# Last mixture layer of an eight-layer network: the shared expert's product placed inside the routing, and another order of the experts' products

## The chip, the cores and the metric

The kernel runs on one Trainium2 chip, on all 8 cores at once. Each core computes the whole network for 4 of the 32 sequences, and no core waits for another. The metric is the device time of the slowest core in microseconds. Before the change it is 512.03 us, the median of three runs (510.63 to 513.22).

## The reference

The reference is a residual stack of eight sublayers over x of 32 sequences x 64 positions x 128 channels: attention, feed-forward, an LSTM with attention, a top-1 mixture of experts, an mLSTM, a quantised feed-forward with a convolution, a sampled attention, and a top-2 mixture of experts. Only the last sublayer is touched by the change:

```python
# _L3_ffn_ref: D 128, H 256, E 8 experts, K 2 of them chosen, and one shared expert (Ws1, Ws2, Ws3)
logits = jnp.einsum('bsd,de->bse', x, Wr) * SCALE
_, idx = jax.lax.top_k(logits + rb, K)
gathered = jnp.take_along_axis(logits, idx, axis=-1)
w = jax.nn.softmax(gathered, axis=-1)
w_full = jnp.sum(jax.nn.one_hot(idx, E, dtype=x.dtype) * w[..., None], axis=-2)
h = jnp.einsum('bsd,edh->bseh', x, W1) * jax.nn.silu(jnp.einsum('bsd,edh->bseh', x, W3))
expert_out = jnp.einsum('bseh,ehd->bsed', h, W2)
out = jnp.einsum('bsed,bse->bsd', expert_out, w_full)
hs = jnp.einsum('bsd,dh->bsh', x, Ws1) * jax.nn.silu(jnp.einsum('bsd,dh->bsh', x, Ws3))
out = out + jnp.einsum('bsh,hd->bsd', hs, Ws2)
# used as: x = x + _L3_ffn_ref(_layernorm(x), ...)
```

## The kernel before

A core holds its activations with the 128 channels on the partitions and its 4 x 64 = 256 tokens as columns. Each engine has a program of its own, written out by hand in the order of its code; semaphores (`wait_ge`, `wait_op`, `then_inc`) join them. Most of the kernel interleaves several sublayers along the 64 steps of the LSTM. The last sublayer stands alone behind the sampled attention: nothing else is left to interleave, so only its own engines' orders matter. It is `last_tensor`, `last_vector` and `last_scalar`, which call `mx_tensor`, `mx_vector` and `mx_scalar` with `second` true; the same three functions also make the second part of the earlier top-1 mixture, with `second` false.

The sublayer computes every expert for every token and weighs the input of the up product by the routing weight. Nine items are worked through: item 0 is the shared expert (weight 1), items 1 to 8 are the routed experts. For each item:

- gate: TensorE multiplies the normalised input `mx_xn` by the gate weights into `GATE_BANK[i % 2]` (two halves of the 256 hidden units; `L988`), and ScalarE takes tanh of half of it into `mx_th` (`L1076`);
- spread: for a routed expert TensorE copies its row of routing weights to all 128 partitions, a bfloat16 matmul with the picking matrix `mx_pick` (`L969`); VectorE multiplies `mx_xn` by it into `mx_xw` ("weigh", `L1029`);
- up: TensorE multiplies `mx_xw` by the up weights (`L997`);
- product: VectorE makes (tanh + 1) x gate (`L1036`), then times up into `mx_hid` (`L1039`); this is the silu product;
- down: TensorE multiplies `mx_hid` by the down weights and accumulates in bank 7 over all items (`L975`).

The fp32 weights and inputs make two matmuls of each product's 128 x 256 half in the trace, so gate, up and down are four matmuls each. Two banks and two buffers of each kind (`ahead` is 2 here) let the next item start before the last one is done.

The routing (`m8_route`) is a chain of some thirty small VectorE operations on 128 x 16 or 128 x 2 elements, each waiting for the one before: logits and bias, `first_best` for the best expert (`m_hot1`), the same again for the second (`m_hot2`), their logits, an exponential on ScalarE, the normalised weights, and three bfloat16 parts of them (`mx_wtok`). TensorE turns those into rows (`L958`), and VectorE copies the rows to `mx_wrow` (`L1052`). `l_fill` issues matmuls of 384 columns whose results nobody reads; they are there to keep TensorE active while it waits (`L808`).

## Time and profile before

| | |
|---|---|
| median of 3 runs | 512.03 us (510.63 to 513.22) |
| the profiled execution | 512.46 us |
| its span, slowest core (core 2) | 510.9 us; the cores lie between 505.5 and 510.9 |
| busy in the span | TensorE 402.8 us (79%), VectorE 275.9 (54%), ScalarE 165.6 (32%), GpSimd 57.4 (11%) |
| chain that ended last | TensorE 49%, VectorE 26%, ScalarE 15%, issue 8%, DMA 2% |
| last sublayer, from its routing matmuls to its last add | 468.4 to 508.8 us |

A span runs from the first to the last instruction of a core; the time of the execution is 1.56 us longer. PE is TensorE (PEld its weight loads), DVE is VectorE, ACT is ScalarE. PEclk is the clock granted to TensorE as a share of its full 2.4 GHz: it is 1.00 or 0.50 at any moment, and a value between them is a mean over a stretch. The busy shares above are means over very different stages, so the rows of the last sublayer alone are what bears on this change.

### The profile page before, as it was taken

What the parts mean: (1) busy time and instruction counts of PE and PEld (TensorE: products, weight loads), DVE (VectorE), ACT (ScalarE), POOL (GpSimd) and SP (SyncE); (2) the same over time, 40 slices, a digit from 0 to 9 for tenths busy, and PEclk for the clock granted to TensorE, in tenths of its full rate; (3) what the DMA queues carried; (4) which work ended last, traced back from release to release, by engine and by line L of the source; (5) the groups of instructions that cost most, each with busy time, mean ns of one, the idle gap of its engine ahead of it and who ended that gap; (6) DMA issues with size and microseconds to landing.
All of it is one profiled execution on the core that took longest, in us unless ns stands there. A gap on an engine that the chain in (4) does not pass through costs nothing.

```text
span 510.9 us, 18284 instructions; the slowest of 8 cores (505.5 to 510.9 us)
## 1 busy us (share of the span) xinstructions
PE 402.8 (79%) x7787; PEld 267.6 (52%) x7787; DVE 275.9 (54%) x1066; ACT 165.6 (32%) x587; POOL 57.4 (11%) x183
## 2 busy tenths in 40 slices
PE   3567978898788888799989888877797646767697
PEld 2455455554445454566665544435676534444475
DVE  2312555556665656667754655664363474474454
ACT  2034343322443332333332322433133432443011
POOL 1630014131111024200020011000000000000000
PEclk9995697857999897989985777995696556777699
DMA  7100233333320000000000000000000000000000
GB/s 230 60 4 1 82 115 109 90 91 96 92 65 3 1 3 4 3 2 3 4 3 3 3 3 1 3 4 0 2 1 1 2 1 0 1 3 2 0 1 11
DMA packets 3825, 14.04 MB, mean 27 GB/s; under 512 B 544, under 2 KB 672, under 8 KB 3488
## 3 DMA queue, kind: packets, MB, share of 16 engines
q1 hardware_dynamic: 3744, 12.87, 8.6%
q8 instruction: 62, 1.02, 0.8%
q14 instruction: 19, 0.16, 0.1%
HBM read 12.73 MB, written 0.13 MB: 25 GB/s over the span
## 4 chain that ended last, share of the span: by engine, by line
PE 49%; DVE 26%; ACT 15%; issue 8%; DMA 2%; POOL 0%; SPq 0%; POOLq 0%; DVEq 0%
PE ps L808 6%; PE ps L814 5%; PE ps L825 4%; PE ps L845 4%; ACT l_p L879 4%; PE ps L293 3%; PE ps L988 3%; DVE l_pt L868 3%; PE ps L997 2%; DVE l_uv L859 2%; ACT l_tt L875 2%; PE ps L975 2%; DVE l_ct L861 2%; DVE l_tt L860 2%; ACT l_tc L877 2%
## 5 line engine op out<-in xcount | busy, mean ns | idle before, releaser
L808 PE MATMUL ps<-l_fill 128*128 128x384 bf16 x229 | 61.2, 389 | 1.8 <-DVE m_l L1244 1.3
L879 ACT ACTIVATE l_p<-ps,l_nmax 128x65 f32<-128x65 f32 x64 | 20.3, 317 | 53.7 <-DVE l_nmax L866 53.5
L825 PE MATMUL ps<-l_cq,l_hm 128*4 128x64 f32 x512 | 20.7, 239 | 20.1 <-DVE l_hm L864 19.7
L859 DVE SCALAR_TENSOR_TENSOR l_uv<-l_tt 128x64 f32<-128x64 f32 x64 | 15.0, 234 | 38.0 <-ACT l_tt L875 37.8
L808 PEld LDWEIGHTS ps<-l_fill 128*128 128x128 bf16 x229 | 21.4, 110 | 22.8 <-issue 15.2
L882 ACT ACTIVATE l_y<-ps,l_rcp 128x32 f32<-128x32 f32 x64 | 18.4, 288 | 41.6 <-PE ps L845 39.9
L875 ACT ACTIVATE l_tt<-ps 128x96 f32<-128x96 f32 x64 | 16.1, 251 | 48.5 <-PE ps L814 48.0
L800 PE MATMUL ps<-pack_lstm,xn 128*4 128x128 f32 x512 | 30.2, 314 | 1.2 <-DVE xn L182 1.2
L814 PE MATMUL ps<-pack_lstm,l_attn 128*4 128x128 f32 x504 | 28.8, 306 | 2.5 <-DVE l_attn L871 1.5
L830 PE MATMUL ps<-pack_lstm,l_hm 128*32 128x128 f32 x512 | 30.4, 312 | 0.3 <-issue 0.3
L835 PE MATMUL ps<-pack_lstm,l_hm 128*4 128x128 f32 x504 | 29.2, 307 | 0.0
L867 DVE TENSOR_TENSOR l_ch<-l_cw,ps 128x256 f32<-128x256 f32 x64 | 27.0, 422 | 4.1 <-PE ps L830 4.1
L877 ACT ACTIVATE l_tc<-l_ct 128x4 f32<-128x4 f32 x64 | 13.1, 205 | 45.2 <-DVE l_ct L861 45.2
L866 DVE TENSOR_REDUCE l_nmax<-ps 128x1 f32<-128x65 f32 x64 | 14.4, 225 | 23.0 <-PE ps L825 22.4
L871 DVE STREAM_TRANSPOSE l_attn<-l_y 128x32 f32<-128x32 f32 x64 | 13.5, 211 | 21.4 <-ACT l_y L882 20.6
L177 DVE RECIPROCAL ln_r<-ln_r 128x124 f32<-128x124 f32 (+3 forms) x9 | 9.3, 1031 | 28.4 <-ACT ln_r L174 28.4
L845 PE MATMUL ps<-l_ch,l_pt 128*4 128x32 f32 x1024 | 20.6, 201 | 4.9 <-DVE l_pt L868 0.4
...
L838 PE MATMUL ps<-l_sum,pack_lstm 128*4 128x1 f32 x512 | 13.8, 165 | 11.3 <-ACT l_p L879 11.2
L825 PEld LDWEIGHTS ps<-l_cq,l_hm 128*4 128x4 f32 x512 | 7.0, 84 | 29.2 <-DVE l_hm L864 28.5
L838 PEld LDWEIGHTS ps<-l_sum,pack_lstm 128*4 128x4 f32 x512 | 7.3, 85 | 27.8 <-ACT l_p L879 25.7
L1076 ACT ACTIVATE mx_th<-ps 128x248 f32<-128x248 f32 (+1 forms) x18 | 8.8, 487 | 39.8 <-PE ps L988 39.5
...
## 6 DMA issues: line engine op xcount, KB each, us to landing
...
```

Source lines behind the costliest of these rows:

```text
L800: nc.tensor.matmul(g[32 * j:32 * j + B], xn[:, t:TOK:T], w_x[:, j, :], start=True, stop=False)
L808: nc.tensor.matmul(ps[:, SC, 128:128 + FILL], l_fill16[:, 0:128], l_fill16[:, 0:FILL], start=True, stop=True)
L814: mm = nc.tensor.matmul(g[32 * j:32 * j + B], l_attn[:, t - 1, 0:B], w_a[:, j, :], start=False, stop=True)
L825: mm = nc.tensor.matmul(score[32 * j:32 * j + B, 0:T], l_hm[:, cut(j, B)], l_cq[:, cut(j, T)], start=False, stop=True)
L830: mm = nc.tensor.matmul(hpart[t % 2][32 * b:32 * b + 32], l_h[:, b:b + 1].broadcast_to([128, 32]), v["wout_h"], start=True, stop=True)
L835: nc.tensor.matmul(g[32 * j:32 * j + B], l_h, w_h[:, j, :], start=False, stop=False)
L845: mm = nc.tensor.matmul(ctxt[t % 2][32 * j:32 * j + B], l_pt[:, 32 * k:32 * k + B], l_ch[:, k, cut(j, 32)], start=k == 0, stop=k == 1)
L859: nc.vector.scalar_tensor_tensor(l_uv[:, :, :], l_tt[:, 0:2, :], 1.0, l_tt[:, 2:5:2, :], ALU.add, ALU.mult).wait_op(l_tanh_ready, t + 1, G ...
L867: nc.vector.tensor_tensor(l_ch[:, :, :], l_cw[:, :, :], spread(hpart[t % 2], 1, 2), ALU.add).wait_op(l_hp_ready, t + 1, GE).then_inc(l_ch_ ...
L875: nc.scalar.activation(l_tt[:, 0:3, :].rearrange("p a b -> p (a b)"), gates_of(t)[:, 0:96], ACT.Tanh, scale=0.5).wait_op(l_gates_ready, t ...
L877: nc.scalar.activation(l_tc[:, :], l_ct[:, 0:B], ACT.Tanh, scale=0.5).wait_op(l_ct_ready, t + 1, GE).then_inc(l_tc_ready, 1)
L879: nc.scalar.activation(l_p[:, :], score, ACT.Exp, bias=l_nmax[:, :], accum_out=l_sum[:, :]).wait_op(l_max_ready, t + 1, GE).then_inc(l_exp ...
```

## The change

The last sublayer gets functions of its own, `m8_tensor`, `m8_vector` and `m8_scalar`, without the slots of the shared functions; the latter lose their branches for `second`. The amount of work is the same: 36 gate, 36 up and 36 down matmuls, 8 spreads, the same VectorE and ScalarE operations, and 12 filling matmuls (before 6 + 4 + 2, now 2 + 2 + 6 + 2). What changes is the order:

- VectorE makes the shared expert's product (both operations) behind the choice of the best expert, in the middle of the routing, instead of behind the copy of the weight rows.
- TensorE issues gate 1 right behind up 0, then down 0 and gate 2, all before the turn of the weights.
- Spreads 0 and 1 stand together behind the turn, in two banks.
- From then on up of the next item stands ahead of down of this one; gate is one item further ahead. In each round: up(i+1), spread, gate(i+2), down(i).
- VectorE's product of item i is made between weigh(i+1) and the final multiplication (`hidden`), and the wait for an earlier down is moved from the product to that final multiplication.
- ScalarE takes tanh of gate 1 ahead of the routing's exponential.

```diff
...
+        LAST_UP, LAST_SPREAD, LAST_N = (UP_BANK, 0), (LNB, 1), 2
...
+            def gate(i):
+                if i >= 2:
+                    pe.wait_ge(mx_product, n + i - 1)
+                for k in range(KH):
+                    mm = nc.tensor.matmul(ps[:, GATE_BANK[i % 2], cut(k, cols)], m8_weight("gate", i, k), mx_xn[:, :], start=True, stop=True)
+                mm.then_inc(mx_gate_ready, 1)
+
+            def up(i):
+                if i >= 2:
+                    pe.wait_ge(mx_hid_ready, n + i - 1)
+                for k in range(KH):
+                    mm = nc.tensor.matmul(ps[:, LAST_UP[i % 2], cut(k, cols)], m8_weight("up", i, k), mx_xw[i % 2][:, :], start=True, stop=True)
+                    if k == 0:
+                        mm.wait_op(mx_xw_ready, n + i + 1, GE)
+                mm.then_inc(mx_up_ready, 1)
...
+            def spread_weight(e):
+                if e == 0:
+                    pe.wait_ge(mx_wrow_ready, LAST_N + 1)
+                if e >= 2:
+                    pe.wait_ge(mx_xw_ready, n + e)
+                nc.tensor.matmul(ps[:, LAST_SPREAD[e % 2], 0:cols], mx_pick[PICK_PARTS][:, e, :], mx_wrow[0:rows, 0:cols], start=True, stop=True).then_inc(mx_spread, 1)
+
+            gate(0)
+            up(0)
+            gate(1)
+            l_fill(2)
+            down(0)
+            gate(2)
+            l_fill(2)
+            pe.wait_ge(m_shifted, 1)
+            l_fill(6)
+            pe.wait_ge(mx_weights, LAST_N + 1)
+            for i in range(PAIRS):
+                mm = nc.tensor.matmul(ps[0:rows, LNB, 64 + NB * i:64 + NB * i + NB], mx_wtok[:, i, :], mx_ident[:, :], start=True, stop=True)
+            mm.then_inc(mx_turned, 1)
+            l_fill(2)
+            spread_weight(0)
+            spread_weight(1)
+            up(1)
+            for i in range(1, len(ITEMS)):
+                if i + 1 < len(ITEMS):
+                    up(i + 1)
+                if i + 2 < len(ITEMS):
+                    spread_weight(i + 1)
+                    gate(i + 2)
+                down(i)
...
+            def product(i):
+                th = mx_th[i % 2][:, 0:KH * cols]
+                nc.vector.scalar_tensor_tensor(th, th, 1.0, ps[:, GATE_BANK[i % 2], 0:KH * cols], ALU.add,
+                                               ALU.mult).wait_op(mx_tanh_ready, n + i + 1, GE).then_inc(mx_product, 1)
+
+            def hidden(i):
+                if i >= 2:
+                    dve.wait_ge(mx_down, n + i - 1)
+                dve.wait_ge(mx_product, n + i + 1)
+                nc.vector.tensor_tensor(mx_hid[i % 2][:, 0:KH * cols], mx_th[i % 2][:, 0:KH * cols], ps[:, LAST_UP[i % 2], 0:KH * cols],
+                                        ALU.mult).wait_op(mx_up_ready, n + i + 1, GE).then_inc(mx_hid_ready, 1)
+
+            weigh(0)
+            dve.wait_ge(mx_routed, LAST_N + 1)
+            for stage in m8_route(0, dve, ps[:, LNB, 0:PAIRS * E].rearrange("p (j e) -> p j e", e=E), PAIRS, NB, LAST_N):
+                if stage == M8_CHOSEN:
+                    product(0)
+                    hidden(0)
+            dve.wait_ge(mx_turned, LAST_N + 1)
+            nc.vector.tensor_copy(mx_wrow[0:rows, 0:cols], ps[0:rows, LNB, 64:64 + cols]).then_inc(mx_wrow_ready, 1)
+            product(1)
+            weigh(1)
+            for i in range(1, len(ITEMS)):
+                if i + 1 < len(ITEMS):
+                    weigh(i + 1)
+                if i > 1:
+                    product(i)
+                hidden(i)
...
+        def m8_scalar(act):
+            n, cols = 9 * LAST_N, TOK
+            for i in range(len(ITEMS)):
+                if i >= 2:
+                    act.wait_ge(mx_hid_ready, n + i - 1)
+                nc.scalar.activation(mx_th[i % 2][:, 0:KH * cols], ps[:, GATE_BANK[i % 2], 0:KH * cols], ACT.Tanh,
+                                     scale=0.5).wait_op(mx_gate_ready, n + i + 1, GE).then_inc(mx_tanh_ready, 1)
+                if i == 1:
+                    nc.scalar.activation(m_l[:, :, :], m_l[:, :, :], ACT.Exp).wait_op(m_shifted, 1, GE).then_inc(m_exp_ready, 1)
...
             step(first_best(dve, here(m_biased), best, here(m_hot1), here(m_cand), tiles_, size))
+            yield M8_CHOSEN
             step(nc.vector.scalar_tensor_tensor(here(m_biased), here(m_hot1), -BIG, here(m_biased), ALU.mult, ALU.add))
...
-            yield from mx_tensor(pe, ROUTE8, 1, True)
+            m8_tensor(pe)
...
```

On TensorE, from the gate product of the shared expert to the first routed products, this stands in a row before:

```order
L988 MATMUL ps<-mx_xn,pack_moe 128x256 x2
L997 MATMUL ps<-mx_xw,pack_moe 128x256 [waits mx_xw_ready]
L997 MATMUL ps<-mx_xw,pack_moe 128x256
L808 MATMUL ps<-l_fill 128x384 x6
L808 MATMUL ps<-l_fill 128x384 [waits m_shifted]
L808 MATMUL ps<-l_fill 128x384 x3
L958 MATMUL ps<-mx_ident,mx_wtok 24x128 [waits mx_weights]
L958 MATMUL ps<-mx_ident,mx_wtok 24x128
L975 MATMUL ps<-mx_hid,pack_moe 128x256 [waits mx_hid_ready]
L975 MATMUL ps<-mx_hid,pack_moe 128x256
L808 MATMUL ps<-l_fill 128x384 x2
L969 MATMUL ps<-mx_wrow,mx_pick 128x256 [waits mx_wrow_ready]
L988 MATMUL ps<-mx_xn,pack_moe 128x256 x2
```

and this now (L1077 is gate, L1084 up, L1091 down, L1102 spread, L1115 the turn, L808 a filling matmul):

```order
L1077 MATMUL ps<-mx_xn,pack_moe 128x256 x2
L1084 MATMUL ps<-mx_xw,pack_moe 128x256 [waits mx_xw_ready]
L1084 MATMUL ps<-mx_xw,pack_moe 128x256
L1077 MATMUL ps<-mx_xn,pack_moe 128x256 x2
L808 MATMUL ps<-l_fill 128x384 x2
L1091 MATMUL ps<-mx_hid,pack_moe 128x256 [waits mx_hid_ready]
L1091 MATMUL ps<-mx_hid,pack_moe 128x256
L1077 MATMUL ps<-mx_xn,pack_moe 128x256 [waits mx_product]
L1077 MATMUL ps<-mx_xn,pack_moe 128x256
L808 MATMUL ps<-l_fill 128x384 x2
L808 MATMUL ps<-l_fill 128x384 [waits m_shifted]
L808 MATMUL ps<-l_fill 128x384 x5
```

```order
L1115 MATMUL ps<-mx_ident,mx_wtok 24x128 [waits mx_weights]
L1115 MATMUL ps<-mx_ident,mx_wtok 24x128
L808 MATMUL ps<-l_fill 128x384 x2
L1102 MATMUL ps<-mx_wrow,mx_pick 128x256 [waits mx_wrow_ready]
L1102 MATMUL ps<-mx_wrow,mx_pick 128x256
L1084 MATMUL ps<-mx_xw,pack_moe 128x256 [waits mx_xw_ready]
L1084 MATMUL ps<-mx_xw,pack_moe 128x256
L1084 MATMUL ps<-mx_xw,pack_moe 128x256 [waits mx_hid_ready,mx_xw_ready]
L1084 MATMUL ps<-mx_xw,pack_moe 128x256
```

Gate 1, down 0 and gate 2 have moved from behind the turn to ahead of it, and nothing but two fills, two spreads and the ups stands between the turn and the rounds.

A round of the routed experts on TensorE before, gate, spread, up, down:

```order
L988 MATMUL ps<-mx_xn,pack_moe 128x256 [waits mx_product]
L988 MATMUL ps<-mx_xn,pack_moe 128x256
L969 MATMUL ps<-mx_wrow,mx_pick 128x256 [waits mx_xw_ready]
L997 MATMUL ps<-mx_xw,pack_moe 128x256 [waits mx_hid_ready,mx_xw_ready]
L997 MATMUL ps<-mx_xw,pack_moe 128x256
L975 MATMUL ps<-mx_hid,pack_moe 128x256 [waits mx_hid_ready]
L975 MATMUL ps<-mx_hid,pack_moe 128x256
```

and now, up, spread, gate, down:

```order
L1084 MATMUL ps<-mx_xw,pack_moe 128x256 [waits mx_hid_ready,mx_xw_ready]
L1084 MATMUL ps<-mx_xw,pack_moe 128x256
L1102 MATMUL ps<-mx_wrow,mx_pick 128x256 [waits mx_xw_ready]
L1077 MATMUL ps<-mx_xn,pack_moe 128x256 [waits mx_product]
L1077 MATMUL ps<-mx_xn,pack_moe 128x256
L1091 MATMUL ps<-mx_hid,pack_moe 128x256 [waits mx_hid_ready]
L1091 MATMUL ps<-mx_hid,pack_moe 128x256
```

The members of a round are the same; up has moved ahead of the spread and the gate, and its item is now one ahead of that of down.

On VectorE, around the choice of the best expert, before:

```order
L1220 TENSOR_REDUCE m_best<-m_cand 128x2 [waits v_step]
L1221 TENSOR_TENSOR m_hot<-m_cand,m_best 128x16 [waits v_step]
L1237 SCALAR_TENSOR_TENSOR m_biased<-m_hot,m_biased 128x16 [waits v_step]
L1217 TENSOR_REDUCE m_best<-m_biased 128x2 [waits v_step]
L1218 TENSOR_TENSOR m_cand<-m_biased,m_best 128x16 [waits v_step]
```

and now (L1145 and L1152 are the product's two operations):

```order
L1322 TENSOR_REDUCE m_best<-m_cand 128x2 [waits v_step]
L1323 TENSOR_TENSOR m_hot<-m_cand,m_best 128x16 [waits v_step]
L1145 SCALAR_TENSOR_TENSOR mx_th<-mx_th,ps 128x512 [waits mx_tanh_ready]
L1152 TENSOR_TENSOR mx_hid<-mx_th,ps 128x512 [waits mx_product,mx_up_ready]
L1340 SCALAR_TENSOR_TENSOR m_biased<-m_hot,m_biased 128x16 [waits v_step]
L1319 TENSOR_REDUCE m_best<-m_biased 128x2 [waits v_step]
```

The two operations of 128 x 512 of the shared expert now stand between the first and the second choice.

On VectorE, behind the end of the routing, before:

```order
L1255 CAST mx_wtok<-m_w 128x2x8 [waits v_step]
L1052 CAST mx_wrow<-ps 24x256 [waits mx_turned]
L1036 SCALAR_TENSOR_TENSOR mx_th<-mx_th,ps 128x512 [waits mx_tanh_ready]
L1039 TENSOR_TENSOR mx_hid<-mx_th,ps 128x512 [waits mx_product,mx_up_ready]
L1029 SCALAR_TENSOR_TENSOR mx_xw<-ps,mx_xn 128x256 [waits mx_spread]
L1029 SCALAR_TENSOR_TENSOR mx_xw<-ps,mx_xn 128x256 [waits mx_up_ready,mx_spread]
L1036 SCALAR_TENSOR_TENSOR mx_th<-mx_th,ps 128x512 [waits mx_tanh_ready]
L1039 TENSOR_TENSOR mx_hid<-mx_th,ps 128x512 [waits mx_product,mx_up_ready]
```

and now (L1162 copies the weight rows, L1140 is weigh):

```order
L1358 CAST mx_wtok<-m_w 128x2x8 [waits v_step]
L1162 CAST mx_wrow<-ps 24x256 [waits mx_turned]
L1145 SCALAR_TENSOR_TENSOR mx_th<-mx_th,ps 128x512 [waits mx_tanh_ready]
L1140 SCALAR_TENSOR_TENSOR mx_xw<-ps,mx_xn 128x256 [waits mx_spread]
L1140 SCALAR_TENSOR_TENSOR mx_xw<-ps,mx_xn 128x256 [waits mx_up_ready,mx_spread]
L1152 TENSOR_TENSOR mx_hid<-mx_th,ps 128x512 [waits mx_product,mx_up_ready]
L1140 SCALAR_TENSOR_TENSOR mx_xw<-ps,mx_xn 128x256 [waits mx_up_ready,mx_spread]
```

Behind the copy only the first operation of item 1's product stands ahead of the first weigh, where both operations of item 0's product stood.

## Rows read from the trace of the kernel before

**Rows 1.** Spans and mean granted clock of two of the cores.
```profile
core 2: 510.9 us, clock 0.810
...
core 7: 505.5 us, clock 0.828
```
**Rows 2.** Stretches, core 2: us; PE, PEld, DVE, ACT, POOL busy; PEclk; DMA; GB/s.
```profile
468.40:475.40 7.00, 4.20 (x22) 2.79 (x22) 5.35 (x31) 0.80 (x2) 0.00 (x0) 1.00 0.00 1
475.40:479.00 3.60, 1.51 (x5) 1.18 (x6) 1.69 (x3) 0.00 (x0) 0.00 (x0) 0.69 0.00 0
479.00:487.07 8.07, 8.07 (x19) 4.41 (x19) 2.13 (x4) 0.79 (x2) 0.00 (x0) 0.50 0.00 0
487.07:508.30 21.23, 20.70 (x90) 15.83 (x89) 12.05 (x20) 3.98 (x7) 0.00 (x0) 1.00 0.01 1
```
**Rows 3.** Timeline, core 2, routing: start, duration, engine, line, output<-inputs, idle before.
```profile
468.87 1.11 PE L988 MATMUL ps<-mx_xn,pack_moe 128*128 128x256 f32 x4
...
469.82 1.03 PE L997 MATMUL ps<-mx_xw,pack_moe 128*128 128x256 f32 x4
...
470.02 0.60 ACT L1076 ACTIVATE mx_th<-ps 128x512 f32<-128x512 f32 x1 [2.67 <-PE ps L988]
...
470.37 0.17 DVE L1221 TENSOR_TENSOR m_hot<-m_cand,m_best 128x16 f32<-128x16 f32 x1
...
470.57 0.17 DVE L1237 SCALAR_TENSOR_TENSOR m_biased<-m_hot,m_biased 128x16 f32<-128x16 f32 x1
470.68 1.14 PE L808 MATMUL ps<-l_fill 128*128 128x384 bf16 x6
...
473.15 0.81 PE L808 MATMUL ps<-l_fill 128*128 128x384 bf16 x4 [1.33 <-DVE m_l L1244]
...
475.22 0.17 DVE L1255 CAST mx_wtok<-m_w 128x16 bf16<-128x16 f32 x1
...
475.54 0.27 PE L958 MATMUL ps<-mx_ident,mx_wtok 128*24 128x128 bf16 x2 [1.58 <-DVE mx_wtok L1255]
475.92 0.41 DVE L1052 CAST mx_wrow<-ps 24x256 bf16<-24x256 f32 x1 [0.52 <-PE ps L958]
476.25 0.67 DVE L1036 SCALAR_TENSOR_TENSOR mx_th<-mx_th,ps 128x512 f32<-128x512 f32 x1
477.02 0.69 DVE L1039 TENSOR_TENSOR mx_hid<-mx_th,ps 128x512 f32<-128x512 f32 x1
...
477.77 2.07 PE L975 MATMUL ps<-mx_hid,pack_moe 128*128 128x256 f32 x4 [1.96 <-DVE mx_hid L1039]
```
**Rows 4.** Timeline, core 2, one round of the routed experts.
```profile
490.07 1.13 PE L997 MATMUL ps<-mx_xw,pack_moe 128*128 128x256 f32 x4
...
491.04 1.03 PE L975 MATMUL ps<-mx_hid,pack_moe 128*128 128x256 f32 x4
...
491.90 1.03 PE L988 MATMUL ps<-mx_xn,pack_moe 128*128 128x256 f32 x4
...
492.86 0.28 PE L969 MATMUL ps<-mx_wrow,mx_pick 24*128 24x256 bf16 x1
...
493.07 1.13 PE L997 MATMUL ps<-mx_xw,pack_moe 128*128 128x256 f32 x4
493.17 0.43 DVE L1029 SCALAR_TENSOR_TENSOR mx_xw<-ps,mx_xn 128x256 f32<-128x256 f32 x1 [1.10 <-PE ps L969]
```
**Rows 5.** Timeline, core 2, the end of the last sublayer.
```profile
507.12 1.13 PE L975 MATMUL ps<-mx_hid,pack_moe 128*128 128x256 f32 x4 [0.47 <-DVE mx_hid L1039]
508.35 0.42 DVE L1066 TENSOR_TENSOR pack_first<-ps,pack_first 128x256 f32<-128x256 f32 x1 [1.29 <-PE ps L975]
```
**Rows 6.** One microsecond behind the routing, core 2, columns as in rows 2.
```profile
476.00:477.00 1.00, 0.00 (x0) 0.00 (x0) 0.92 (x2) 0.00 (x0) 0.00 (x0) 0.88 0.00 0
```
**Rows 7.** Timeline, core 7, entry of the last sublayer.
```profile
466.17 0.18 DVE L1221 TENSOR_TENSOR m_hot<-m_cand,m_best 128x16 f32<-128x16 f32 x1
...
466.51 1.72 PE L997 MATMUL ps<-mx_xw,pack_moe 128*128 128x256 f32 x4
```

More of the change, by code:

```diff
@@ L963, in spread_weight @@
                 if e == 0:
-                    if second and c == 1:
-                        l_fill(2)
                     pe.wait_ge(mx_wrow_ready, n + 1)
-                if e >= ahead:
-                    pe.wait_ge(mx_xw_ready, 9 * n + 2 + e - ahead)
-                nc.tensor.matmul(ps[:, spread_bank[e % ahead], 0:cols], mx_pick[parts][:, e, :], mx_wrow[0:parts * E, 0:cols],
+                if e >= 1:
+                    pe.wait_ge(mx_xw_ready, 9 * n + 1 + e)
+                nc.tensor.matmul(ps[:, LNB, 0:cols], mx_pick[1][:, e, :], mx_wrow[0:E, 0:cols],
                                  start=True, stop=True).then_inc(mx_spread, 1)
@@ L979, in down @@
                 mm.then_inc(mx_down, 1)
-            q = h + ROUTE if second else h + 1
+            q = h + 1
             for i, e in enumerate(ITEMS):
@@ L1010, in mx_tensor, with mx_vector @@
             down(len(ITEMS) - 1)
[L1012 to L1015 removed]
+        def mx_vector(dve, h, c, route):
+            tiles_, size, n = mx_sizes(c)
             cols = tiles_ * size
[L1017 to L1019 removed]
+            have(dve, "moe1")
+            nln = ln_index(c, 0)
             dve.wait_ge(ln_done, nln + 1)
@@ new lines, in m8_tensor, with down @@
+        def m8_tensor(pe):
+            n, cols, rows = 9 * LAST_N, TOK, PICK_PARTS * E
+            have(pe, "moe2")
+            pe.wait_ge(mx_picked, 2)
+            pe.wait_ge(ln_done, LN_MIX8 + 1)
+            for i in range(PAIRS):
+                mm = nc.tensor.matmul(ps[:, LNB, cut(i, E)], mx_xn[:, cut(i, NB)], v["router2"], start=True, stop=True)
+            mm.then_inc(mx_routed, 1)
+            def gate(i):
[12 more added lines that the diff above has]
+                mm.then_inc(mx_up_ready, 1)
+            def down(i):
+                for k in range(KH):
+                    mm = nc.tensor.matmul(ps[:, MIX_OUT, 0:cols], m8_weight("down", i, k), mx_hid[i % 2][:, cut(k, cols)], start=i == 0 and k == 0,
+                                          stop=i == len(ITEMS) - 1 and k == KH - 1)
+                    if k == 0:
+                        mm.wait_op(mx_hid_ready, n + i + 1, GE)
+                mm.then_inc(mx_down, 1)
+            def spread_weight(e):
[14 more added lines that the diff above has]
+            pe.wait_ge(mx_weights, LAST_N + 1)
+            for i in range(PAIRS):
+                mm = nc.tensor.matmul(ps[0:rows, LNB, 64 + NB * i:64 + NB * i + NB], mx_wtok[:, i, :], mx_ident[:, :], start=True, stop=True)
[11 more added lines that the diff above has]
+                down(i)
@@ new lines, in m8_vector, with weigh @@
+        def m8_vector(dve):
+            n, cols, rows = 9 * LAST_N, TOK, PICK_PARTS * E
+            have(dve, "moe2")
+            dve.wait_ge(ln_done, LN_MIX8 + 1)
+            def weigh(i):
+                if i >= 2:
+                    dve.wait_ge(mx_up_ready, n + i - 1)
+                if i == 0:
+                    nc.vector.tensor_scalar(mx_xw[0][:, :], mx_xn[:, :], 0.5, None, ALU.mult).then_inc(mx_xw_ready, 1)
+                else:
+                    nc.vector.scalar_tensor_tensor(mx_xw[i % 2][:, :], ps[:, LAST_SPREAD[ITEMS[i] % 2], 0:cols], 0.5, mx_xn[:, :],
+                                                   ALU.mult, ALU.mult).wait_op(mx_spread, 8 * LAST_N + i, GE).then_inc(mx_xw_ready, 1)
+            def product(i):
[12 more added lines that the diff above has]
+                if stage == M8_CHOSEN:
+                    product(0)
+                    hidden(0)
[9 more added lines that the diff above has]
+                hidden(i)
+            dve.wait_ge(mx_down, n + 9)
+            nc.vector.tensor_tensor(x_bt[:, :, :], ps[:, MIX_OUT, 0:cols].rearrange("p (b t) -> p b t", b=B), x_bt[:, :, :], ALU.add).then_inc(x_done, 1)
```

89 lines of the change are left out of this document (34 added, 55 removed).

## The prediction

> **What bounds the kernel now.** I read the spans of the cores first, then the chain of waits, then the last sublayer by stretches and its timeline. Core 2 sets the time; core 7 runs 5.4 us shorter [rows 1]. The last sublayer stands alone at the end of each core's program, so whatever it gets shorter comes off the span one for one: no other work is behind it. The reader is to see three parts in the stretches [rows 2]. From 468.4 to 475.4 VectorE's routing chain sets the pace, while TensorE has 4.2 us of work in 7.0 us, some of it fills. From 475.4 to 479.0 TensorE is busy 1.5 us of 3.6. From 479.0 on TensorE is busy all the time, first at half the clock (0.50 until 487.07), then at full clock.
>
> The timeline of the routing shows why. After the last routing cast (475.22) come the turn (475.54), the copy of the rows (475.92), then both operations of the shared expert's product (476.25 and 477.02), and only then down 0 at 477.77, though tanh of the shared gate had been there since 470.62 [rows 3]. TensorE idles 1.33, 1.58 and 1.96 us in three places around this [rows 3], the granted clock falls at about 476.8 (a mean of 0.88 over the microsecond from 476, so 0.24 us of it at half) [rows 6], and it is back at 487.07 [rows 2]. In this low stretch down 0, gate 1, up 1 and gate 2 are made: down 0 takes 2.07 us [rows 3] against 1.03 at full clock [rows 4].
>
> **The change, part by part.**
>
> *The shared product inside the routing.* The choice of the best expert ends at 470.54, tanh at 470.62 [rows 3]. So the first operation starts at about 470.65 and takes 0.67; the second starts 0.10 behind its end (as 476.25 + 0.67 = 476.92 to 477.02) and takes 0.69, which gives 472.11 [rows 3]. Up 0 must be there: it starts at 469.82 and is done by 471 [rows 3]. The next routing step starts at 472.14 instead of 470.57, a delay of 1.57 us of the whole chain behind it. This is a cost on the path. The last cast then ends at 475.39 + 1.57 = 476.96.
>
> *Gate 1, down 0, gate 2 on TensorE.* These take 0.86 us each at full clock (491.04 to 491.90) [rows 4]. Gate 1 follows up 0 from 470.68, down 0 waits for the product at 472.11, gate 2 ends at about 473.9, two fills follow. The routing's exponential is asked for when the four fills of 473.15 are released, 1.57 later than now, at about 474.6, and tanh of gate 1 is done by 472.5, so ScalarE delays nothing. These three cost nothing: the routing chain hides them, where before they stood behind it. Were that cover gone they would cost 2.6 us.
>
> *From the weights to the first routed up.* The turn starts 0.15 behind the cast (475.39 to 475.54), the copy 0.38 behind that, and it takes 0.41 [rows 3]: 477.11, 477.49, 477.90. The first operation of product 1 starts 0.08 before the copy's record ends (476.25 against 476.33) and takes 0.67 [rows 3]: 478.49. The two spreads start 0.15 behind the copy, at 478.05, and a spread is ready for VectorE after 0.31 (492.86 to 493.17) [rows 4], which is before 478.49. Weigh 1 takes 0.43 [rows 4], from 478.51 to 478.94; up 1 starts 0.06 later (as down 0 at 477.77 behind 477.71) [rows 3]: 479.00. The product operation ahead of weigh 1 thus costs 0.15 us over the spread, counted here.
>
> *The rounds.* A round of up, down, gate and spread takes 493.07 − 490.07 = 3.00 us: three groups of 0.86, and 0.42 for a spread with what it loses on both sides [rows 4]. The new round has the same members and I take the same 3.00. Nothing in it should wait: weigh of the coming up is made a round earlier, VectorE needs 0.43 + 0.67 + 0.69 = 1.8 us of the 3.0, and hidden i is ready about 2 us before down i. The order of the trace doesn't show a gate behind a spread; up behind a spread takes 1.13, up to 0.10 over a group without one (1.03) [rows 4]. Bounds are therefore 0.10 less and 0.10 more for each of six rounds, 0.6 either way; I take 0, the value of the nearest row.
>
> *The sum at full clock.* Up 1 starts at 479.00 and takes 0.86; six rounds of 3.00 are 18.00; up 8 starts at 497.86. It is ready 1.15 later (as gate 0 at 468.87 is for tanh at 470.02) [rows 3], at 499.01; hidden 8 takes 0.69, down 8 starts at 499.76, which is behind the end of down 7 (497.86 + 1.72 = 499.58). The last add starts 1.23 behind it (507.12 to 508.35) [rows 5], at 500.99, where it starts at 508.35 now. The change is −7.36 us. On the profiled execution's own time of 512.46 us (span 510.9) that is 505.1 us; the median before lies 0.43 lower, so I forecast 504.7 us.
>
> *The clock.* Of these 7.4 us about half comes from the clock: of the time from 477.77 to 487.07 that TensorE worked at half clock, 9.3 us, half is lost [rows 2, 3]. The forecast takes it that the clock isn't lowered in the new order. What speaks for it: the long idle stretches shrink. Gate 1, down 0 and gate 2 fill the part before 473.9, six fills stand at 474.7 to 475.8; what is left are about 1.3 us ahead of the turn and 0.55 us between spreads and up 1, against 1.33, 1.58 and 1.96 now [rows 3]. What speaks against: the trace has no such stretch at either level, so the price is bounded from both sides. The least is nothing; the most is that it falls at 476.8 and comes back at 487.07 as now, which leaves 8.1 us of work from 479.0 at half clock, 4.0 us lost. I take nothing, since the work added before the fall is more than what stood there before.
>
> The clock of before falls although no idle stretch around it is longer than 1.96 us [rows 3, 6]. The Trainium skill (TensorE: Matmul & The Clock Gate, "HAM oscillation — how this bites in real kernels") tells of a clock that is lost across waits of 3 to 5 us for a DMA. By that alone this clock would not have fallen; it did, so short idle stretches in a row are enough here, and the rule can't vouch for the new order either, whose stretches are short too. That raises the chance of the first rival below and leaves the sum as it is.
>
> **The rivals.**
>
> 1. *The clock falls all the same, in the routing or at the handover.* For it: TensorE in the new order still has no more than fills, turn and spreads between 474 and 479, and a core whose program stands elsewhere to the clock's changes may meet them worse. Against it: more work than before. With half of the low work of the bound above (4 us of it) 2.0 us go: 506.7 us; with all, 508.7 us. I call it 507.0.
>
> 2. *A core enters the sublayer at low clock.* On core 7 up 0 starts 0.16 us behind the end of the choice (466.35) and lasts until 468.23, at half clock [rows 7]; there VectorE in the new order would wait for it in the middle of the routing, and the chain resumes at about 468.25 + 0.05 + 0.69 + 0.03 = 469.0 instead of 466.38 (466.35 + 0.03): a delay of 2.6 us in place of 1.57. Core 7 has 5.4 us to spare [rows 1]; if it happens on the slowest core, 1.0 us of the gain goes: 505.7 us.
>
> 3. *The new order doesn't do what it says:* the rounds bind on VectorE or on ready signals, since up now stands ahead. If each of the six rounds took a full ready signal more (1.15 us), the gain would shrink to 0.5: 511.5 us. Against it: 1.2 us of slack on VectorE in each round.
>
> 4. *Slower than before: the clock stays low through the routed experts.* Work at half clock costs half of its time. From 479.0 on, the 7.4 us are used up when the clock stays low for 14.7 us, to beyond 493.7; low to the end it would cost 22 us, 519 to 527 us in all. I price it at 516. Against it: with TensorE busy without a gap the clock came back after 9.3 us [rows 2, 3], and the new rounds are as dense.
>
> **How the numbers follow.** Forecast (504.7, its own range 503.4 to 505.8): 0.60. Rival 1: 0.24. Rival 2: 0.07. Rival 3: 0.05. Rival 4: 0.04. Between the three runs before lie 2.6 us. The range from 503.2 to 508.7 leaves out rivals 3 and 4 and little of the rest. About 0.5% (2.6 us) is what a measurement of this kernel can tell from no change: faster by more means below 509.5, which the forecast and rivals 1 and 2 give, 0.91, and a part of rival 3 if its waits are smaller, 0.01: 0.92 in all. Within 0.5% is the rest of rival 3, 0.04. Slower is rival 4, 0.04.
>
> **What would show it.** In the changed kernel's timeline: two VectorE operations of 0.67 and 0.69 us between the two choices, and a gap of 1.57 us there; down 0 and gate 2 over before the exponential; up 1 1.9 us behind the turn's start (479.00 − 477.11); rounds of 3.00 us with VectorE ready early; a granted clock of 1.00 from the routing matmuls to the last down; and the last add 32.1 us behind the start of gate 0 (500.99 − 468.87) instead of 39.5 (508.35 − 468.87). The forecast is wrong if the clock shows 0.50 behind the turn, if up 1 starts more than 2.5 us behind the turn, or if a round is longer than 3.1 us.

## The result

| | before | changed |
|---|---|---|
| median, first session (6 runs each) | 511.70 us (510.63 to 513.22) | 504.94 us (503.25 to 506.17) |
| ratio of the changed to the one before | | 0.9863, 95% interval 0.9842 to 0.9885 |
| profiled execution | 512.46 us, span 510.9 us (core 2) | 504.77 us, span 503.2 us (core 0) |
| first routing matmul to last add, the core that sets the time | 39.92 us | 32.34 us |

The changed kernel is 6.8 us faster by the medians, 7.7 us by the profiled executions. The forecast was 504.7 us. In two later sessions, beside new runs of the kernel before, the ratio was 0.9842 (0.9805 to 0.9879) and 0.9837 (0.9809 to 0.9866).

The measure that the rest of the text uses is the **length of the last sublayer** on a core: from the start of its first routing matmul (4 x 128x8) to the start of the last add. On cores whose clock changes at the same places of the program it repeats to 0.1 us, while the whole time hangs on how early the slowest of eight cores gets there. In the profile before, the cores reach that matmul between 463.8 and 468.4 us, in the profile after between 461.1 and 468.4; the part ahead of it is the same program. Seven cores of the profile before have lengths of 39.87 to 40.00 us, core 7 has 39.18. After the change seven have 32.34 or 32.35 us and core 3 has 34.10. The recorded expectations below say "from gate 0"; their 39.9 and 32.3 us are the lengths from the routing matmul, and gate 0 starts 0.44 us behind it (39.5 and 31.9 us from there). In the comparisons below all lengths are from the routing matmul.

The spans of three cores in the profile after:

```profile
core 0: 503.2 us, clock 0.837
...
core 2: 496.7 us, clock 0.859
core 3: 497.8 us, clock 0.849
```

Core 2 set the time before [rows 1] and is now among the first; core 0 is last because its entry is late, not because its last sublayer is long.

Core 0's last sublayer by stretches (columns as in rows 2):

```profile
468.36:476.90 8.54, 7.05 (x34) 4.99 (x34) 6.65 (x33) 1.89 (x4) 0.00 (x0) 1.00 0.00 1
476.90:478.74 1.84, 1.08 (x7) 0.36 (x7) 1.40 (x4) 0.00 (x0) 0.00 (x0) 1.00 0.00 0
478.74:500.70 21.96, 21.89 (x94) 16.60 (x94) 12.48 (x22) 3.58 (x6) 0.00 (x0) 1.00 0.00 1
```

Against [rows 2] TensorE's work in the routing has risen from 4.20 us in 7.0 to 7.05 in 8.5. The second stretch, from just ahead of the turn to the first routed up, is 1.84 us. The 8 us at half clock (0.50) are gone: the granted clock is 1.00 in all three stretches, the full 2.4 GHz.

The same stage in core 0's timeline:

```profile
468.39 0.58 PE L1070 MATMUL ps<-pack_moe,mx_xn 128*128 128x8 f32 x4 [0.79 <-DVE mx_xn L182]
...
470.33 0.17 DVE L1323 TENSOR_TENSOR m_hot<-m_cand,m_best 128x16 f32<-128x16 f32 x1
...
470.61 0.69 DVE L1145 SCALAR_TENSOR_TENSOR mx_th<-mx_th,ps 128x512 f32<-128x512 f32 x1
...
471.40 0.69 DVE L1152 TENSOR_TENSOR mx_hid<-mx_th,ps 128x512 f32<-128x512 f32 x1
...
472.00 0.17 DVE L1340 SCALAR_TENSOR_TENSOR m_biased<-m_hot,m_biased 128x16 f32<-128x16 f32 x1
...
472.14 1.13 PE L1091 MATMUL ps<-mx_hid,pack_moe 128*128 128x256 f32 x4
...
473.11 1.03 PE L1077 MATMUL ps<-mx_xn,pack_moe 128*128 128x256 f32 x4
...
474.46 0.20 ACT L1182 ACTIVATE m_l<-m_l 128x4 f32<-128x4 f32 x1 [2.16 <-DVE m_l L1347]
...
476.64 0.17 DVE L1358 CAST mx_wtok<-m_w 128x16 bf16<-128x16 f32 x1
...
476.96 0.27 PE L1115 MATMUL ps<-mx_ident,mx_wtok 128*24 128x128 bf16 x2 [1.25 <-DVE mx_wtok L1358]
...
477.34 0.41 DVE L1162 CAST mx_wrow<-ps 24x256 bf16<-24x256 f32 x1 [0.52 <-PE ps L1115]
477.68 0.67 DVE L1145 SCALAR_TENSOR_TENSOR mx_th<-mx_th,ps 128x512 f32<-128x512 f32 x1
...
478.28 0.74 DVE L1140 SCALAR_TENSOR_TENSOR mx_xw<-ps,mx_xn 128x256 f32<-128x256 f32 x2
...
478.74 1.99 PE L1084 MATMUL ps<-mx_xw,pack_moe 128*128 128x256 f32 x8 [0.46 <-DVE mx_xw L1140]
```

Against [rows 3]: both operations of the shared product (L1145, L1152) stand behind the choice of the best expert, and the next step of the routing (L1340) starts at 472.00. Down 0 (L1091) and gate 2 (L1077) run while the routing goes on, and gate 2 is over before the routing's exponential (474.46). Behind the copy of the rows (477.34) only 0.94 us pass until weigh 1, and up 1 starts at 478.74.

A round in the same timeline, and the end:

```profile
483.66 0.28 PE L1102 MATMUL ps<-mx_wrow,mx_pick 24*128 24x256 bf16 x1
483.87 0.73 PEld L1077 LDWEIGHTS ps<-mx_xn,pack_moe 128*128 128x128 f32 x4
483.87 1.13 PE L1077 MATMUL ps<-mx_xn,pack_moe 128*128 128x256 f32 x4
...
484.62 0.84 PEld L1091 LDWEIGHTS ps<-mx_hid,pack_moe 128*128 128x128 f32 x4
484.84 1.03 PE L1091 MATMUL ps<-mx_hid,pack_moe 128*128 128x256 f32 x4
...
486.66 0.28 PE L1102 MATMUL ps<-mx_wrow,mx_pick 24*128 24x256 bf16 x1
...
500.73 0.42 DVE L1172 TENSOR_TENSOR pack_first<-ps,pack_first 128x256 f32<-128x256 f32 x1 [1.29 <-PE ps L1091]
```

From spread to spread 3.00 us (483.66 to 486.66), as in [rows 4], in the order spread, gate, down, up (the up between 484.84 and 486.66 isn't shown). PEld rows are weight loads.

### The profile page after: what moved, and what is told of

The parts are those of the page before. It is cut to its first block, busy times and chain, and to the rows that moved or that the text cites. A ratio compares the mean times of both kernels' runs of the same rounds, so it can differ in the third digit from the quotient of the medians.

```text
span 503.2 us, 18284 instructions; the slowest of 8 cores (496.7 to 503.2 us)
## 1 busy us (share of the span) xinstructions
PE 388.9 (77%) x7787; PEld 261.7 (52%) x7787; DVE 276.9 (55%) x1066; ACT 165.6 (33%) x587; POOL 57.8 (11%) x183
## 3 DMA queue, kind: packets, MB, share of 16 engines
q8 instruction: 62, 1.02, 0.8%
## 4 chain that ended last, share of the span: by engine, by line
PE 46%; DVE 27%; ACT 16%; issue 9%; DMA 2%; POOL 0%; SPq 0%; POOLq 0%; DVEq 0%
PE ps L814 5%; PE ps L825 4%; PE ps L808 4%; ACT l_p L879 4%; PE ps L845 4%; DVE l_uv L859 3%; DVE l_pt L868 3%; ACT l_tt L875 3%; DVE l_ct L861 2%; ACT l_tc L877 2%; DVE l_nmax L866 2%; DVE l_tt L860 2%; PE ps L293 2%; DVE l_hm L864 2%; ACT L174 2%
## 5 line engine op out<-in xcount | busy, mean ns | idle before, releaser
L808 PE MATMUL ps<-l_fill 128*128 128x384 bf16 x229 | 56.6, 365 | 1.3 <-ACT ln_r L174 0.8
L859 DVE SCALAR_TENSOR_TENSOR l_uv<-l_tt 128x64 f32<-128x64 f32 x64 | 17.5, 274 | 37.2 <-ACT l_tt L875 37.2
L808 PEld LDWEIGHTS ps<-l_fill 128*128 128x128 bf16 x229 | 20.4, 106 | 19.9 <-issue 11.8
L800 PE MATMUL ps<-pack_lstm,xn 128*4 128x128 f32 x512 | 28.8, 300 | 1.2 <-DVE xn L182 1.2
L830 PE MATMUL ps<-pack_lstm,l_hm 128*32 128x128 f32 x512 | 29.2, 301 | 0.0
L835 PE MATMUL ps<-pack_lstm,l_hm 128*4 128x128 f32 x504 | 27.8, 294 | 0.0
L1973 ACT ACTIVATE shared<-ps,pack_mid 128x512 f32<-128x512 f32 x20 | 13.4, 686 | 12.7 <-PE ps L1867 12.4
```

What stands on the lines that cost most here:

```text
L800: nc.tensor.matmul(g[32 * j:32 * j + B], xn[:, t:TOK:T], w_x[:, j, :], start=True, stop=False)
L808: nc.tensor.matmul(ps[:, SC, 128:128 + FILL], l_fill16[:, 0:128], l_fill16[:, 0:FILL], start=True, stop=True)
L830: mm = nc.tensor.matmul(hpart[t % 2][32 * b:32 * b + 32], l_h[:, b:b + 1].broadcast_to([128, 32]), v["wout_h"], start=True, stop=True)
L835: nc.tensor.matmul(g[32 * j:32 * j + B], l_h, w_h[:, j, :], start=False, stop=False)
L859: nc.vector.scalar_tensor_tensor(l_uv[:, :, :], l_tt[:, 0:2, :], 1.0, l_tt[:, 2:5:2, :], ALU.add, ALU.mult).wait_op(l_tanh_ready, t + 1, G ...
```

## The experiments

All kernels below compute the whole network. The lengths are those of one profiled execution each, on eight cores.

### Where the gain comes from: the clock or the order

**e1.** The kernel before, with more filling matmuls in its last sublayer alone:

```diff
 def turn():
-    l_fill(6)
+    l_fill(12)
     pe.wait_ge(m_shifted, 1)
-    l_fill(4)
+    l_fill(12)
...
     turn()
+    l_fill(9)
     down(0)
```

> The kernel before, with 33 filling matmuls in the last sublayer's routing instead of 10 (12 ahead of the shifted logits, 12 behind, 9 between the turn and down 0). Measured by the last sublayer's length on a core, from the start of gate 0 to the start of the last add: 39.9 us in the kernel before, 32.3 us in the changed one. Theory A (about half of the gain is the clock): the clock stays at 1.00, and of the 9.3 us at half clock 4.65 are saved: 35.3 us. Theory B (the gain is the new order's, the clock only goes along): no more than 0.5 us saved, 39.4 to 39.9 us.

Measured: 35.63 us on all eight cores (506.43 us, one run, beside 512.11 us for the kernel before). Two stretches of core 4 (columns as in rows 2), and down 0 in its timeline:

```profile
467.10:476.50 9.40, 8.37 (x48) 5.08 (x48) 6.77 (x33) 0.80 (x2) 0.00 (x0) 1.00 0.00 1
476.50:503.00 26.50, 25.31 (x110) 18.73 (x108) 14.78 (x25) 4.78 (x8) 0.00 (x0) 1.00 0.00 1
```
```profile
476.11 1.13 PE L975 MATMUL ps<-mx_hid,pack_moe 128*128 128x256 f32 x4 [0.39 <-DVE mx_hid L1041]
```

The granted clock is 1.00 throughout, and down 0 takes 1.13 us where it took 2.07 [rows 3]. The added fills delay nothing: from the routing matmul to down 0 it is 9.35 us, before 9.34. Theory A holds: with no change of the order, holding the clock saves 39.92 − 35.63 = 4.29 us, and with the clock held the new order is worth the other 35.63 − 32.34 = 3.29 us. I had reckoned 4.65 for the clock, since the 9.3 us at half clock include the waits in them.

**e2.** The changed kernel without its 12 fills:

```diff
 gate(1)
-l_fill(2)
 down(0)
 gate(2)
-l_fill(2)
-pe.wait_ge(m_shifted, 1)
-l_fill(6)
 pe.wait_ge(mx_weights, LAST_N + 1)
...
 mm.then_inc(mx_turned, 1)
-l_fill(2)
```

> The changed kernel without its 12 filling matmuls in the last sublayer. Theory A (without activity between 473.9 and 479 the clock falls once more): the length from gate 0 to the last add is 34 to 36.4 us instead of 32.3, with a granted clock of 0.50 over the first rounds. Rival (gate 1, down 0 and gate 2 in the routing are enough to hold the clock): 32.3 us.

Measured: 34.66 to 35.06 us on seven cores and 36.79 on core 3, which entered at half clock and lies 0.4 us above the expected range (509.28 us for the whole, one run). Core 1's timeline on TensorE:

```profile
477.36 3.78 PE L1084 MATMUL ps<-mx_xw,pack_moe 128*128 128x256 f32 x8 [0.30 <-DVE mx_xw L1135]
```

Up 1 and up 2 take 3.78 us for eight matmuls; at full clock it was 1.99 in the profile after. The moved products alone don't hold the clock: the fills beside them are worth 2.3 to 2.7 us.

### What each part of the order is worth

**e3.** The changed kernel with the rounds of before:

```diff
 spread_weight(0)
-spread_weight(1)
-up(1)
 for i in range(1, len(ITEMS)):
+    if i > 2:
+        gate(i)
     if i + 1 < len(ITEMS):
-        up(i + 1)
-    if i + 2 < len(ITEMS):
-        spread_weight(i + 1)
-        gate(i + 2)
-    down(i)
+        spread_weight(i)
+    up(i)
+    if i >= 2:
+        down(i - 1)
+down(len(ITEMS) - 1)
```

> The changed kernel with the rounds of before: one spread in front, then gate, spread, up, down of the item before; the shared product, gate 1, down 0 and gate 2 stay inside the routing. Theory A (up one ahead is worth only the tail: at the end gate 8, tanh, product and hidden stand in line again): from gate 8 to the last add 4.46 us as before, in all 0.5 us more: 32.8 us. Theory B (up one ahead is what makes the gain): 35 us or more.

Measured: 32.89 to 32.91 us on the five cores that entered at full clock, so 0.56 us more than 32.34 (507.82 us for the whole, one run). The end in core 4's timeline:

```profile
495.13 1.03 PE L1077 MATMUL ps<-mx_xn,pack_moe 128*128 128x256 f32 x4
...
498.36 1.13 PE L1091 MATMUL ps<-mx_hid,pack_moe 128*128 128x256 f32 x4 [0.48 <-DVE mx_hid L1152]
499.60 0.42 DVE L1172 TENSOR_TENSOR pack_first<-ps,pack_first 128x256 f32<-128x256 f32 x1 [1.29 <-PE ps L1091]
```

From gate 8 (495.13) to the add (499.60) it is 4.47 us, and the last down waits 0.48 us for `mx_hid` as before [rows 5]. Up one ahead takes the wait out of this place only; in the middle of the rounds neither order waits. Of the 3.29 us of the order 0.56 are the rounds', and the rest, 35.63 − 32.90 = 2.73, is the work moved into the routing, with what the insertion costs taken off.

This run also shows the second rival. Cores 2, 3 and 5 entered at half clock; core 5:

```profile
469.32 0.99 PE L1070 MATMUL ps<-pack_moe,mx_xn 128*128 128x8 f32 x4 [0.34 <-DVE mx_xn L182]
...
471.66 0.17 DVE L1323 TENSOR_TENSOR m_hot<-m_cand,m_best 128x16 f32<-128x16 f32 x1
...
472.89 0.69 DVE L1145 SCALAR_TENSOR_TENSOR mx_th<-mx_th,ps 128x512 f32<-128x512 f32 x1 [1.05 <-ACT mx_th L1179]
...
473.84 0.69 DVE L1152 TENSOR_TENSOR mx_hid<-mx_th,ps 128x512 f32<-128x512 f32 x1 [0.27 <-PE ps L1084]
...
474.45 0.17 DVE L1340 SCALAR_TENSOR_TENSOR m_biased<-m_hot,m_biased 128x16 f32<-128x16 f32 x1
```

The choice ends at 471.83, but VectorE waits 1.05 us for tanh and 0.27 us for up 0; the routing goes on at 474.45, 2.6 us behind the choice. The three cores have 34.27, 34.44 and 34.42 us, 1.4 to 1.5 us more than the other five. On core 5 that splits in two. From the choice (471.66) to the next routing step it is 2.79 us, against 1.67 on core 0 of the profile after (470.33 to 472.00): 1.12 us are the insertion's. The other 0.40 us stand ahead of the choice: from the routing matmul to it there are 2.34 us (469.32 to 471.66) against 1.94 (468.39 to 470.33), since the routing matmul itself takes 0.99 us at half clock in place of 0.58.

**e4.** The changed kernel with the shared product behind the copy of the rows:

```diff
 for stage in m8_route(...):
-    if stage == M8_CHOSEN:
-        product(0)
-        hidden(0)
+    pass
...
 nc.vector.tensor_copy(mx_wrow[0:rows, 0:cols], ...)
-product(1)
+product(0)
+hidden(0)
 weigh(1)
+product(1)
```

On TensorE down 0 stands behind the turn, gate 2 behind the two spreads, and four fills are where those two stood.

> The changed kernel with the shared expert's product behind the copy of the weight rows, as before; so down 0 and gate 2 stand behind the turn again, gate 1 stays ahead, and the rounds stay new. Theory A (the insertion's 1.6 us are well spent, since it lets 1.7 us of TensorE's work and the clock's fill move into the routing): the clock falls at the same place as before, and the length is 37 to 38.5 us. Rival (the insertion is a cost alone): 30.7 us, that is 32.3 less 1.6.

Measured: 36.56 to 36.79 us on seven cores, one of which (core 0) entered at half clock, and 37.12 on core 1 (508.25 us, one run). TensorE of core 6, and the two half microseconds in which its clock falls and comes back:

```profile
476.94 2.07 PE L1091 MATMUL ps<-mx_hid,pack_moe 128*128 128x256 f32 x4 [1.96 <-DVE mx_hid L1151]
...
480.11 2.08 PE L1077 MATMUL ps<-mx_xn,pack_moe 128*128 128x256 f32 x4
```
```profile
475.60:476.10 0.50, 0.00 (x0) 0.00 (x0) 0.49 (x1) 0.00 (x0) 0.00 (x0) 0.75 0.00 0
...
482.60:483.10 0.50, 0.50 (x4) 0.45 (x3) 0.00 (x0) 0.22 (x1) 0.00 (x0) 0.93 0.00 0
```

The rival (30.7 us) falls. Without the insertion TensorE stands idle 1.96 us ahead of down 0, as before, and down 0 and gate 2 run at half clock (2.07 and 2.08 us). My own range began at 37.0 and was missed by 0.2 to 0.4 us on seven cores: on core 6 the clock came back 6.8 us behind its fall (475.85 to 482.67 by the two means), where I had taken the 10.2 us of the kernel before. The run takes the order and the clock away together; a version with the product behind the copy and the clock held was not run. An estimate of it: on core 6 TensorE worked 5.7 us at half clock (476.94 to 482.67), and half of that, 2.9 us, taken off 36.62 leaves 33.8 us. So of the 4.3 us that this core loses some 1.4 would be the order's and 2.9 the clock's.

### Can the rounds be made shorter

A round loses 0.42 us by its spread, though the 256 columns of a spread take 0.11 us each when spreads stand in a row. So I put them in a row.

**e6.** Six spreads in front, two in each of three banks, the last two as a pair in the second round:

```diff
+def m8_spread_out(e):
+    at = TOK * (e % 2)
+    return ps[:, LAST_SPREAD[e // 2 % len(LAST_SPREAD)], at:at + TOK]   # banks LNB, 1, 2
...
-spread_weight(0)
-spread_weight(1)
+for e in range(FRONT):   # 6
+    spread_weight(e)
...
 if i + 2 < len(ITEMS):
-    spread_weight(i + 1)
+    if i == 2:
+        spread_weight(6)
+        spread_weight(7)
     gate(i + 2)
```

VectorE's weigh now waits for both spreads of its bank, so that no engine reads a bank while TensorE writes to it.

> The changed kernel with six spreads instead of two in front of the first routed up, two to a bank in three banks, and the last two as a pair in the second round. Theory (a round of 3.00 us is three groups of 0.86 and 0.42 for the spread and its two changes of kind, so rounds without one take 2.58): six times 0.42 less 0.53 for the pair is 2.0 us, plus 0.1 for the second spread ahead of weigh 1: 30.4 us from the first routing matmul to the last add, 1.9 us off the time. Rival (rounds are held by VectorE or by ready signals, not by TensorE): 32.3 us, no gain.

The changed kernel itself ran beside it:

> The changed kernel itself, beside the versions below on one chip. From the first routing matmul to the last add 32.34 us on a core that enters at full clock and keeps it; 34.1 us where the clock falls at the handover; if a core enters at half clock, the wait in the middle of the routing makes it 1.0 us (forecast) to 1.5 us longer. Time 503 to 506 us.

Measured: 30.46 to 30.48 us on all eight cores, against 32.34 to 32.36 on seven cores of the changed kernel in the same session (its core 4 entered at half clock: 33.77). TensorE of core 2:

```profile
475.83 0.81 PE L1107 MATMUL ps<-mx_wrow,mx_pick 24*128 24x256 bf16 x6 [0.23 <-DVE mx_wrow L1169]
...
481.56 1.13 PE L1082 MATMUL ps<-mx_xn,pack_moe 128*128 128x256 f32 x4
...
484.25 1.03 PE L1082 MATMUL ps<-mx_xn,pack_moe 128*128 128x256 f32 x4
...
486.84 1.03 PE L1082 MATMUL ps<-mx_xn,pack_moe 128*128 128x256 f32 x4
```

Six spreads take 0.81 us together (475.83), and from gate to gate it is 2.69 us (481.56 to 484.25) and then 2.59 (to 486.84), three groups of 0.86, instead of 3.00. The gain of 1.88 us is the 1.9 of the expectation, so the rounds are TensorE's; the rival falls. The whole time was 502.73 us (500.40 to 504.83), ratio 0.9821 (0.9773 to 0.987); the changed kernel had 503.56 us (502.08 to 505.74). These intervals overlap: four runs of the slowest of eight cores don't tell 1.9 us apart, the lengths do.

### The clock at the handover and at the entry

**e7.** As e6, with 12 fills for 6 behind the shifted logits and 3 for 2 behind the turn:

```diff
 pe.wait_ge(m_shifted, 1)
-l_fill(6)
+l_fill(12)
...
 mm.then_inc(mx_turned, 1)
-l_fill(2)
+l_fill(3)
```

> As the six spreads, with 12 instead of 6 filling matmuls behind the shifted logits and 3 instead of 2 behind the turn. Theory (the fall of the clock at the handover, seen on core 3 of the changed kernel's profile, comes from the idle time ahead of the turn): 30.4 us on every core that enters at full clock, no fall on any. Rival (the fall comes from elsewhere, or the fills delay the turn): a fall on some core, or 30.6 us and more.

Why it was tried: in the profile after, one core of eight has the forecast's first rival. Core 3, by stretches and on TensorE:

```profile
471.50:475.00 3.50, 3.42 (x8) 2.53 (x8) 1.04 (x3) 0.00 (x0) 0.00 (x0) 0.51 0.00 0
475.00:495.20 20.20, 20.13 (x87) 15.17 (x86) 11.52 (x20) 3.58 (x6) 0.00 (x0) 1.00 0.01 1
```
```profile
471.58 3.66 PE L1084 MATMUL ps<-mx_xw,pack_moe 128*128 128x256 f32 x8 [0.47 <-DVE mx_xw L1140]
```

Its clock is at half from 471.6 to 475.0, and ups 1 and 2 take 3.66 us in place of 1.99; the core's length is 34.10 us, 1.76 more. It had 5.4 us to spare and didn't set the time. Over the three profiles of the changed kernel (24 core lengths) this happened on 2 cores, and entering at half clock on 1.

Measured in e7: 30.47 or 30.48 us on all eight cores, no fall on any; 502.06 us (500.62 to 504.37), ratio 0.9814 (0.9771 to 0.9857). But e6 had no fall either, and the fall was on only 2 of 24 cores without these fills, so that this run doesn't show that the fills prevent it. It shows that they cost nothing.

The record shows something that goes with the fall, though no run tests it. In the three profiles of the changed kernel the granted clock is at half for a while ahead of the last sublayer and comes back. On 21 of the 24 cores it came back 1.1 to 2.1 us ahead of the routing matmul, and on one 4.0 us behind it (the core that entered at half clock). On the other two it came back within 0.2 us of the routing matmul, and these are the two whose clock fell at the handover. In e6 and e7 it came back at least 1.0 us ahead on all sixteen cores, so neither run had a core on which the added fills could have shown their worth.

**e8.** As e7, with fills in the sublayer ahead, where TensorE waits for VectorE's last sums:

```diff
 yield h + d7_chunk(NK, 1) + 2
+if c == 1:
+    l_fill(16)
 pe.wait_ge(d7_ctx_ready, 2 * c + 2)
```

> As the last one, with 16 filling matmuls more ahead of the sampled attention's last transpose, where TensorE stands idle for 4 us and the clock falls before the last normalisation. Theory (the clock falls because of that idle stretch): it doesn't fall, the normalisation's and the output product's matmuls run at full clock, no core enters the last sublayer at half clock, and the last transpose to the last add gets 1 us shorter. Rival (16 fills at half clock last 5.1 us and delay the transpose): 0 to 1 us longer.

Measured: 501.69 us (501.39 to 501.72), ratio 0.9801 (0.9778 to 0.9823). TensorE of core 0:

```profile
451.20 2.77 PE L808 MATMUL ps<-l_fill 128*128 128x384 bf16 x16
455.97 0.30 PE L1890 MATMUL ps<-pack_first,d_ctok 128*128 128x128 f32 x1 [2.00 <-DVE d_ctok L1938]
...
457.72 0.67 PE L160 MATMUL ps<-pack_first 128*128 128x256 f32 x2 [0.60 <-DVE pack_first L1959]
...
462.99 0.58 PE L1075 MATMUL ps<-pack_moe,mx_xn 128*128 128x8 f32 x4 [0.63 <-DVE mx_xn L182]
```

and of core 0 of e7, without those fills:

```profile
454.65 0.45 PE L1888 MATMUL ps<-pack_first,d_ctok 128*128 128x128 f32 x1 [4.24 <-DVE d_ctok L1936]
...
456.85 1.19 PE L160 MATMUL ps<-pack_first 128*128 128x256 f32 x2 [0.60 <-DVE pack_first L1957]
...
462.64 0.58 PE L1075 MATMUL ps<-pack_moe,mx_xn 128*128 128x8 f32 x4 [1.06 <-DVE mx_xn L182]
```

The first normalisation product takes 0.67 us instead of 1.19, and from the transpose to the routing matmul it is 7.02 us (455.97 to 462.99) instead of 7.99 (454.65 to 462.64): 0.97 us, as the theory said; six other cores have 0.67 us there too, core 7 has 1.16. The rival falls: the fills took 2.77 us (451.20), and the transpose still waited 2.00 us for VectorE behind them. Yet the clock isn't held to the end. On seven cores it falls in the normalisation and is back before the routing. On core 4 it fell 0.1 us ahead of the routing matmul:

```profile
464.86 0.99 PE L1075 MATMUL ps<-pack_moe,mx_xn 128*128 128x8 f32 x4 [1.27 <-DVE mx_xn L182]
465.70 2.05 PE L1082 MATMUL ps<-mx_xn,pack_moe 128*128 128x256 f32 x4
467.55 1.91 PE L1089 MATMUL ps<-mx_xw,pack_moe 128*128 128x256 f32 x4
```

Its gates and up 0 ran at half clock, and its length was 32.74 us, 2.3 more than the 30.5 of the others. So two parts of the theory failed: the clock does fall before the last sublayer, and a core can still enter at half clock. By the whole time e8 can't be told from e7: the intervals of their ratios overlap.

**e9, e10.** The changed kernel and e8's once more, in five rounds:

> The changed kernel itself in five rounds on the same chip as the next. Time 503.5 to 505 us; ratio to before 0.984 to 0.987.

> Six spreads in front and 23 fills more (6 behind the shifted logits, 1 behind the turn, 16 ahead of the last transpose of the sampled attention). Theory (1.9 us from the spreads, 0.8 us from the normalisation at full clock): 2.7 us less than the changed kernel on the same chip, 501 to 502.3 us, ratio to before 0.979 to 0.982. Rival (the slowest core is one whose clock falls at another place, and it keeps most of the gain): less than 1.3 us under the changed kernel.

Measured: 504.16 us (503.30 to 505.80), ratio 0.9837 (0.9809 to 0.9866), and 502.29 us (500.82 to 504.12), ratio 0.9804 (0.9771 to 0.9837). The second is 1.87 us below the first, between the 2.7 of the theory and the 1.3 of its rival, and the intervals of the ratios overlap, so the times decide between neither. The stages do show the theory's prices: the lengths are 32.33 to 32.36 us on seven of eight cores (33.87 on one) and 30.45 to 30.48 us on all eight, and from the last transpose to the routing matmul it is 7.99 or 8.00 us on all eight and 7.01 or 7.02 on seven of eight (7.34 on one). That is 1.88 and 0.98 us; the medians show less of it, and are of six runs each that lie 2.5 and 3.3 us apart. The last version is ahead of both kernels in each of the two sessions.

## Why the prediction was right, and which of its terms missed

- **The stage adds one for one.** Right: the length fell by 7.58 us and the profiled execution by 7.69. The median fell by 6.8 in the first session and 8.0 and 8.7 in the later ones. The differences are in when the slowest core gets to the last sublayer, which the forecast did not treat and which moves by some us from run to run. In the two profiled executions it got there at the same time, 468.43 and 468.39 us, which is why their difference is so near the stage's. So it is partly luck that the forecast lies 0.2 us from the median of 504.94: the stage gave 0.22 us more than the sum, the median before came out at 511.70 with more runs in place of 512.03, and the six runs of the changed kernel lie 2.9 us apart.
- **The insertion, 1.57 us.** The next routing step would have started 0.20 behind 470.33, at 470.53, and started at 472.00: 1.47 us. The 0.1 is the end of a VectorE record, which the next operation doesn't wait for; I had counted that overlap at the copy (0.08) and not here.
- **Down 0, gate 1 and gate 2 cost nothing.** Right on core 0: gate 2 is over at 474.14, before the routing's exponential at 474.46. The worth of the moved work is 2.73 us with the clock held (e1 and e3), and 4.2 us or more together with the clock that it helps to hold (e4, which leaves gate 1 ahead).
- **From the turn to up 1, 1.89 us.** 1.78 (476.96 to 478.74). Weigh 1 started at 478.28, 0.07 before the end of the product's record (477.68 + 0.67 = 478.35), where I had put it 0.02 behind.
- **Rounds of 3.00 us, TensorE's.** Right: 3.00, and VectorE is done early: it waits up to 1.19 us for the spread. e6 shows from the other side that they are TensorE's.
- **The sum at full clock.** 32.12 us from gate 0 to the last add were forecast; 31.90 were measured (468.83 to 500.73). The step from 39.48 is 7.58 instead of 7.36.
- **"About half comes from the clock".** e1: 4.29 of 7.58 us, 57%. The size was 4.65 in my text, 0.4 too large.
- **The clock stays up.** Right on seven of eight cores. The reason that I gave (more work than before) is half of it: e2 shows that the moved products alone don't do it, and e4 that the 12 fills alone don't either. What brings the fall on single cores stays open: the eight cores run the same program, and on some the clock changed at other places of it. What sets those places was not tested; what goes with the fall is told at e7.
- **Rival 1** (0.24) came true on a core that didn't set the time: 1.76 us against the 2.0 reckoned. **Rival 2** (0.07) came true on three cores of e3 and once in the changed kernel, with lengths 1.4 to 1.5 us above the others'. The step itself was right: I reckoned a delay of 2.6 us in place of 1.57, 1.0 more, and on core 5 of e3 the chain resumed 2.6 us behind the end of the choice, 1.12 later than on a core at full clock (on the core of the changed kernel 1.02). VectorE waits for tanh first there (1.05 us), but up 0 is what ends last. The other 0.4 us of the lengths stand ahead of the choice and are lost before the change too, on a core that enters so: core 7 had 2.35 us from the routing matmul to the choice (463.82 to 466.17), core 2 1.94. **Rivals 3 and 4** were not seen; e6 speaks against 3 and the granted clock against 4.
